# When the next image's statistics are taken, and the order of stores and loads on the queue, in a lambda-convolution block

### What does this kernel compute?

```python
def lambda_layer(x, ...):
    q = bn(conv1x1(x, q_w), ...)            # 4 heads x 16
    k = conv1x1(x, k_w)                     # 16
    v = bn(conv1x1(x, v_w), ...)            # 32
    pos = position_lambdas(emb, v)          # 15 x 15 convolution of v, 16 of them
    k = softmax(k, axis=1)
    content_lambda = einsum('bkm,bvm->bkv', k, v2)
    content_out = einsum('bhkn,bkv->bhvn', q, content_lambda)
    position_out = einsum('bhkn,bkvn->bhvn', q, pos)
    return (content_out + position_out).reshape(B, HEADS * dim_v, H, W)

def block(x):                               # x already group-normalised
    h = relu(bn(conv1x1(x, conv1_w), ...))  # 512 -> 128
    h = lambda_layer(h, ...)
    h = relu(bn(h, ...))
    h = bn(conv1x1(h, conv3_w), ...)        # 128 -> 512
    return relu(h + x)

out = x + block(_gn(x))                     # _gn: 32 groups, mean and variance per image
```

### Which lines change?

In the first stage it moves the statistics parts to later units, gives VectorE slots 5 of unit 1 and 1 of unit 2, moves `gm`, `gv` and the square root to earlier places and splits `gn_var` in two. On the queue, the last store of q goes ahead of the third load of q, the fourth load of q ahead of the store of v, and output tiles 4 to 7 are stored between v's store and v's load.

```diff
--- before.py
+++ after.py
@@ -37,11 +37,11 @@
 GUARD = 8
 
 
-BY_DVE = {0: (1, 5), 1: (1, 3), 2: (3,), 3: (3,), 4: (3,), 5: (1, 3, 5, 7)}
+BY_DVE = {0: (1, 5), 1: (1, 3, 5), 2: (1, 3), 3: (3,), 4: (3,), 5: (1, 3, 5, 7)}
 ACT_SLOTS = [(u, s) for u in range(UNITS) for s in range(NS) if s not in BY_DVE[u]]
 DVE_SLOTS = [(u, s) for u in range(UNITS) for s in range(NS) if s in BY_DVE[u]]
 
-STATS_AT = {0: (0, 0, 0, 0, 0, 1, 1, 1), 1: (1, 1, 1, 2, 1, 1, 2, 1), 2: (1, 1, 1, 2, 1, 1, 2, 1), 3: (1, 1, 1, 1, 1, 2, 1, 1)}
+STATS_AT = {1: (0, 0, 0, 0, 2, 2, 2, 2), 2: (1, 1, 1, 2, 1, 1, 2, 1), 3: (2, 2, 2, 2, 2, 2, 2, 0)}
 
 
 VEC_TILES = [0, 2, 3, 5, 7, 8, 10, 12, 13, 15]
@@ -81,7 +81,7 @@
         elif name[0] == "r":
             out[name] = int(name[1])
         elif name in ("gm", "gv"):
-            out[name] = int(name == "gv")
+            out[name] = 1
         elif name.startswith("o3"):
             out[name] = 2 + int(name[3:]) % 2
         else:
@@ -278,7 +278,7 @@
         h_in = [sem(f"h_in{i}") for i in range(2)]
 
         PRO = front_only() + lead_names()
-        LAM = lam_names()[:-2] + ["gm"] + lam_names()[-2:] + ["gv"]
+        LAM = lam_names()[:-4] + ["gm"] + lam_names()[-4:-2] + ["gv"] + lam_names()[-2:]
         LAM_END = lam_names()
         MIX = mix_names()
         END = [f"o{n // 4}.{n % 4}" for n in range(16)]
@@ -322,7 +322,7 @@
         BEFORE_PRO = prior(PRO, AT_PRO, {})
         BEFORE_LAM = prior(LAM, AT_LAM, LAST_LEAD)
         BEFORE_LAM_END = prior(LAM_END, AT_LAM_END, LAST_LEAD)
-        BEFORE_MIX = prior(MIX, AT_MIX, {0: "w5.6", 1: "gv", 2: "acc2", 3: "acc3"})
+        BEFORE_MIX = prior(MIX, AT_MIX, {0: "w5.6", 1: "w5.7", 2: "acc2", 3: "acc3"})
         BEFORE_END = prior(END, AT_END, {0: "w5.6", 1: "w5.7", 2: "acc2", 3: "acc3"})
 
         def image_of(name, b):
@@ -459,12 +459,14 @@
                 store_out(b, 2)
                 store_q(b + 1, 2)
                 store_out(b, 3)
+                store_q(b + 1, 3)
                 load_q(b + 1, 2)
-                store_q(b + 1, 3)
+                load_q(b + 1, 3)
                 store_v(b + 1)
-                load_q(b + 1, 3)
+                for n in range(4, 8):
+                    store_out(b, n)
                 load_v(b + 1)
-                for n in range(4, 16):
+                for n in range(8, 16):
                     store_out(b, n)
             e = B - 1
             for j in range(NCH):
@@ -656,9 +658,9 @@
                             last.then_inc(sum_full, 1)
                         elif u == 0 and i == 3:
                             last.then_inc(first_done, 1)
+                        if with_next and (u, i) == (UNITS - 2, 1):
+                            step(AT_LAM, before, "gm", image_lam, b)
                         if with_next and (u, i) == (UNITS - 2, 2):
-                            step(AT_LAM, before, "gm", image_lam, b)
-                        if with_next and (u, i) == (UNITS - 1, 0):
                             step(AT_LAM, before, "gv", image_lam, b)
 
             pe.wait_ge(setup_scaled, 1)
@@ -763,10 +765,10 @@
                                 sums(b, 0, 0)
                             if u == 2 and s == 7:
                                 sums(b, 0, 2)
+                            if with_next and (u, s) == (UNITS - 2, 6):
+                                sqrt_of_var(b + 1)
                     else:
                         sums(b, 1, 0)
-                        if with_next:
-                            sqrt_of_var(b + 1)
                         sums(b, 1, 2)
 
             def front(name, at, im, with_reload):
@@ -885,9 +887,11 @@
                 chain(nc.vector.tensor_tensor(gtmp[:, :], gtmp[:, :], gtmp[:, :], ALU.mult))
                 nc.vector.tensor_tensor(gve[:, :], gtmp[:, :], mv[:, :, 1], ALU.add).then_inc(gve_ready, 1)
 
-            def gn_var(chain, at, im):
+            def gn_var(at, im):
                 dve.wait_ge(gv_full, im + 1)
                 nc.vector.tensor_scalar(gvar[:, :], ring[at["gv"]][:, 0:CT], EPS, None, ALU.add).then_inc(gvar_ready, 1)
+
+            def gn_rstd(chain, im):
                 dve.wait_ge(sqrt_done, im + 1)
                 chain(nc.vector.reciprocal(rstd[:, :], rstd[:, :]))
                 newton(chain, gvar[:, :], rstd[:, :], gtmp[:, :])
@@ -927,8 +931,10 @@
                         for s in range(NS):
                             if (u + 1, s) in DVE_SLOTS:
                                 slot(AT_LAM[f"w{u + 1}.{s}"], b, u + 1, s)
+                            if with_next and (u, s) == (UNITS - 2, 3):
+                                gn_mean(chain, AT_LAM, b + 1)
                             if with_next and (u, s) == (UNITS - 2, 5):
-                                gn_mean(chain, AT_LAM, b + 1)
+                                gn_var(AT_LAM, b + 1)
                             if u == 2 and s == 6:
                                 sums(b, 0, 1)
                             if u == 3 and s == 0:
@@ -942,7 +948,7 @@
                     else:
                         if with_next:
                             assert n == 8 * NCH
-                            gn_var(chain, AT_LAM, b + 1)
+                            gn_rstd(chain, b + 1)
                         sums(b, 1, 1)
                         sums(b, 1, 3)
 
@@ -1103,7 +1109,8 @@
                 last = stats_part(0, n)
             gn_aggregate(chain, last, 0)
             gn_mean(chain, AT_PRO, 0)
-            gn_var(chain, AT_PRO, 0)
+            gn_var(AT_PRO, 0)
+            gn_rstd(chain, 0)
             mixed(chain, PRO, AT_PRO, 0, 0)
             keep_for_output(chain)
             pre = chain.n
```

### Where does the old version spend its time?

The page is one execution under the profiler, slowest core; times in us unless marked ns, Lnnn a source line. Parts: engine busy times, 40 slices in busy tenths (PEclk is TensorE's granted clock), DMA queues, the critical chain, the costliest instruction groups (busy, mean ns, idle before and its releaser), DMA issues.

```text
span 5145.2 us, 120758 instructions
## 1 busy us (share of the span) xinstructions
PE 4617.9 (90%) x49366; PEld 2712.5 (53%) x49366; DVE 2959.7 (58%) x4695; ACT 2286.6 (44%) x2816; POOL 747.9 (15%) x433
## 2 busy tenths in 40 slices
PE   4888999888999988999999999999989999999997
PEld 2555555554555554555555555555555555555554
DVE  4466565565555565655655556556556555566564
ACT  1444445444444444444444444444444444444443
POOL 0011111111110111111111101111011111111111
PEclk8899999999999999999889999999999999999998
DMA  3778767778777787777786777877777877778766
GB/s 95 222 251 292 256 223 262 249 260 294 239 232 257 252 283 261 223 257 248 259 290 216 247 250 255 293 252 225 257 259 263 289 220 243 255 255 295 257 219 231
DMA packets 537174, 1284.17 MB, mean 250 GB/s; under 512 B 43048, under 2 KB 225324, under 8 KB 528556
## 3 DMA queue, kind: packets, MB, share of 16 engines
q1 hardware_dynamic: 471276, 1017.22, 60.4%
q10 hardware_dynamic: 65472, 260.05, 13.7%
HBM read 844.79 MB, written 432.33 MB: 248 GB/s over the span
## 4 chain that ended last, share of the span: by engine, by line
PE 49%; issue 14%; DMA 12%; DVE 8%; SPq 7%; POOL 5%; ACT 4%; ACTq 0%; POOLq 0%; DVEq 0%
PE ring L523 16%; DMA X<-x_dram 10%; PE ring L649 10%; PE ring L504 9%; POOL X L1175 5%; PE ring L579 4%; PE ring L530 3%; PE ring L603 2%; DVE st L871 2%; PE ring L535 2%; SPq L400 2%; SPq L358 2%; PE ring L613 2%; DMA q_parts<-region 1%; ACT region L789 1%
## 5 line engine op out<-in xcount | busy, mean ns | idle before, releaser
L698 ACT COPY region<-ring 126x1024 f32<-126x1024 f32 x1184 | 1164.1, 1016 | 1101.3 <-PE ring L504 1092.0
L579 PE MATMUL ring<-h,w3T 128*128 128x512 f32 x2048 | 1009.6, 636 | 105.7 <-DVE S L1018 73.6
L504 PE MATMUL ring<-Qt,Ep 96*126 96x256 bf16 x5120 | 832.8, 302 | 177.1 <-DVE region L698 80.4
L523 PE MATMUL ring<-X,w1e 128*128 128x512 f32 x2048 | 908.0, 596 | 29.3 <-DVE w1e L895 29.3
L649 PE MATMUL ring<-region,V 126*32 126x128 f32 x24576 | 866.7, 285 | 26.6 <-issue 26.2
L504 PEld LDWEIGHTS ring<-Qt,Ep 96*126 96x126 bf16 x5120 | 605.2, 148 | 420.2 <-issue 167.8
L649 PEld LDWEIGHTS ring<-region,V 126*32 126x32 f32 x24576 | 668.6, 114 | 245.5 <-issue 237.6
L698 DVE COPY region<-ring 126x1024 f32<-126x1024 f32 x352 | 430.2, 1222 | 616.1 <-PE ring L504 616.1
L871 DVE BATCH_NORM_STATS2 st<-X 128x6 f32<-128x512 f32 x1024 | 624.5, 678 | 212.1 <-DMA X<-x_dram 212.1
L579 PEld LDWEIGHTS ring<-h,w3T 128*128 128x128 f32 x2048 | 387.7, 201 | 534.9 <-issue 388.4
L523 PEld LDWEIGHTS ring<-X,w1e 128*128 128x128 f32 x2048 | 385.0, 191 | 496.9 <-issue 493.6
(11 more groups left out here) (127 smaller groups left out, 2960.3 us busy)
## 6 DMA issues: line engine op xcount, KB each, us to landing
X<-x_dram SPq DMA_DIRECT2D x132, 2048.0 KB, 20.2
out_dram<-X SPq DMA_DIRECT2D x512, 512.0 KB, 9.6
X<-x_dram ACTq DMA_DIRECT2D x124, 2048.0 KB, 10.5
Qt<-q_parts SPq DMA_DIRECT2D x768, 128.0 KB, 2.8
V<-v_windows SPq DMA_DIRECT2D x96, 1024.0 KB, 9.4
lambda_sums<-S SPq DMA_DIRECT2D x64, 1024.0 KB, 4.1
h<-lambda_sums SPq DMA_DIRECT2D x256, 256.0 KB, 4.9
q_parts<-region SPq DMA_DIRECT2D x128, 256.0 KB, 3.3
```

What stands on the lines that cost most here:

```text
L504: last = nc.tensor.matmul(dst[0:TROWS, i * 256:(i + 1) * 256], taps(u, xo, yo), Q[:, :, xo * BLK + yo, :], start=(i % 2 == 0), stop=True, ...
L523: last = nc.tensor.matmul(dst[:, hh * HALF:(hh + 1) * HALF], w1e[:, c, :], X[:, j, c, hh * HALF:(hh + 1) * HALF], start=(c == 0), stop=(c ...
L579: last = nc.tensor.matmul(dst[:, yb * HALF:(yb + 1) * HALF], w3T[:, t, :], src, start=True, stop=True)
L698: return engine_copy(dst, src)
```

### How fast was the old version?

| | |
|---|---|
| time, median of 3 | 5148.84 us (5134.06 to 5149.53) |
| profiled execution, its own time | 5146.99 us |
| its span | 5145.2 us |
| TensorE busy | 4617.9 us (90%) |
| VectorE busy | 2959.7 us (58%) |
| ScalarE busy | 2286.6 us (44%) |
| GpSimd busy | 747.9 us (15%) |
| mean granted TensorE clock | 0.935 of full speed |
| tap products L504 into ring | 5120 matmuls, mean 302 ns |
| statistics parts L871 | 1024, mean 678 ns |

### What happened to the run time?

New time over old: 0.9838, so faster.

The changed kernel takes 5061.0 us (median; 5056.49 to 5064.58), against 5148.74 us for the kernel before in the same comparison: 87.7 us less, ratio 0.9838 with a 95% interval of 0.9825 to 0.9851. It is faster.

The account below looks back on a forecast made before the run. The prediction took TensorE to bound the stage, stopped once per image by a late VectorE eviction. Its terms, -106 (evictions) - 40 (coefficients' chain) - 30 (half clock) + 40 (new idle) = -136 us, gave 5012 us, range 4920 to 5105.

Parts of the forecast that it names:

- What bounds the stage, and what the change removes: First stage: TensorE bounds it and waits once per image for VectorE's late eviction; statistics placed behind w2.3 free it.
- 80.4 + 97.0 = 177.4 us, 60% of it, 106 us: TensorE's idle time before the tap products (L504) for VectorE's evictions: 177.4 us, 60% expected to go, 106 us.
- About 1 us per image, 30 us, of less half-clock time: TensorE's clock in some images: six us at 0.50 cost three; about 1 us per image saved, 30 us.
- VectorE falls behind in the crowded unit, 40 us of new idle: Before the small products: 14 statistics parts and two more evictions add 40 us idle; the opposing case, falling behind, gives 5190 us.
- The last coefficients' chain, moved ahead, some 40 us: Before L523 and around the two small products: most of 29.3 us and as much again freed, some 40 us.
- The reordered queue leaves TensorE's waits alone: Stores and loads reordered on the queue: no change to TensorE's waits; v arrives later, but before its first use.

### Why was the prediction right in direction and too large?

The prediction said 5012 us, range 4920 to 5105; 5061.0 us were measured. Direction and range held, the gain was 88 us instead of 136.

**Where the time went: the main cause.** Of the change's 1.62%, 0.95 to 0.98 points come from moving the two small products of the next image's statistics, the square root and the scaling of the weights ahead: alone they made the kernel 50 us faster (ratio 0.9902), and the change without them lost 49 us of its gain (ratio 0.9933 instead of 0.9838); the intervals leave each some 12 to 15 us either way. TensorE no longer waits for the scaled weights at the start of the second stage (29.3 us in all before, 3.2 after), nor behind the mean's product (7.9 us before). The later statistics gave about 22 us alone (0.9957), the queue's order about 12 (0.9976).

**"What bounds the stage, and what the change removes": right.** The prediction held that VectorE's wait for x stood in front of its eviction of the tap products of slot w2.3 (unit 2, slot 3), that TensorE waited for this eviction once per image, and that statistics placed behind it would free both. With the statistics alone put behind that slot TensorE's waits for VectorE's evictions fell from 80.4 to 11.5 us, in the whole change to 8.4 us, and VectorE's wait for x from 212.1 to 1.7 us.

**"80.4 + 97.0 = 177.4 us, 60% of it, 106 us": the step that failed.** This is what the prediction took for that wait. 80.4 us is the idle time of the matmuls of the tap products (L504) behind VectorE's evictions, 97.0 us that of the weight loads for the same products. They are two views of the same gaps, and were added: in the trace before, 80.3 of the 80.4 us lie inside the 97.0. What could be won was 80.4 us, and 72.0 of it was won as idle time (80.4 - 8.4). The prediction's 106 us is half as much again.

**"About 1 us per image, 30 us, of less half-clock time": failed.** The mean granted clock was 0.935 before and 0.932 after, with the statistics alone 0.932; the time at half clock adds up to 675 us in the trace before and to 692 in the trace after. A wait of TensorE went, but in the image looked at after the change the clock fell behind the pause that came instead (0.61 in the 4 us after it).

**"VectorE falls behind in the crowded unit, 40 us of new idle": failed in cause, near in size by luck.** VectorE kept up: 8.4 us of waits for its evictions are left. But 43.2 us (2.4 to 45.6) came up as a pause inside the short matmuls of unit 1 (the products with `Vrem`, 32 after each quarter of the unit's sums), which the wait for VectorE, 48 matmuls earlier, had covered before. Over all places of such pauses it is 34.9 us more (35.6 to 70.5). It came with the statistics' places alone (44.1 us), so it is the price of exactly the wait that was removed. It is not the traffic of x: with three quarters of it left out, and the transfer engines 20% busy, the pause was there in 27 of 31 passes and longer (2.31 us on average against 1.39). Shown is that it stands at fixed counts of instructions some 256 apart and ends 2.3 to 2.6 us after a 16 KB packet of instructions begins; that the refill causes it is the reading that fits, no run controlled the refill itself.

**"The last coefficients' chain, moved ahead, some 40 us": right, sized low.** Moving the small products, the square root and the scaling of the weights gave 49 to 50 us. The chain's own wait was foreseen; besides, the two small products now take less of TensorE's time, as their successors don't wait behind them (0.64 us from the mean's product to the next before, 0.24 after).

**"The reordered queue leaves TensorE's waits alone": failed, by little.** Alone it won about 12 us: VectorE waited 195.7 us for x instead of 212.1, and TensorE 7.7 us for q instead of 15.0. Beside the later statistics the first part should have little left to win (VectorE's wait for x was 0.4 us with these alone); no run shows it apart. v arrived in time, as said: no wait of TensorE for v stands in the trace after.

Set right, the large idle terms are -72 for VectorE's evictions, -26 and -8 for the weights and the mean, -7 for q, +43 for the new pause: -70 us, beside the measured fall of TensorE's idle time, 527.3 to 456.7 us. The smaller ones nearly cancel (+6 for the output products' wait for VectorE, -5 for pauses in front of the sums).

### What carries over to other kernels?

Take what can be won by removing a wait from the matmuls' idle time alone: the idle time of the weight loads lies over it (here 80.3 of 80.4 us), and the sum of both overstates the prize. Work on which the next stage hangs, a chain of small operations and tiny products, is worth moving ahead even when its wait is under 1 us per pass; here it was the larger half of the gain. And before a wait of the bounding engine is counted as won, look at what it covers: the next one may be 48 matmuls on, and give back half (here 35 of 72 us).

### What did the runs show of the hardware that was not expected?

TensorE can stand still with no engine or transfer to wait for: 1.2 to 2.3 us in every pass of the loop of the kernel after, before the same matmul (364, counted from the first content product), and 4.06 us on average before matmul 615 when the short matmuls of unit 1 were moved to unit 2. The places are fixed counts of instructions, about 256 apart, whatever the instructions are, and each pause ends 2.3 to 3.2 us after a 16 KB packet on the instruction queue begins; no pass of any trace reached matmul 364 sooner than 2.3 us behind it. Emptying the transfer engines (busy share 0.20 instead of 1.02) did not shorten it. Twice the paused time (135.7 instead of 70.5 us) did not make the kernel slower either, as TensorE then spent 578 instead of 692 us at half clock; no run shows why.
